# Tile 0's first output piece moved inside tile 1's last weight chunks, and one weight chunk's cast and matmuls reordered, in a bag-of-words MLP

**Profile.** One profiled execution on the slowest core, in us unless ns is written; L12 is line 12 of the kernel. 1 busy time (PEld: TensorE's weight loads), 2 busy tenths in 40 slices (PEclk: granted clock), 3 DMA queues, 4 the chain that ended last, 5 costly groups with the idle time before them and its releaser, 6 DMA issues.

```text
span 45.3 us, 958 instructions; the slowest of 8 cores (44.7 to 45.3 us)
## 1 busy us (share of the span) xinstructions
PE 37.9 (84%) x392; PEld 31.2 (69%) x392; DVE 28.3 (62%) x66; ACT 22.2 (49%) x29; POOL 0.7 (2%) x6
## 2 busy tenths in 40 slices
PE   0699995699999999699999999999999999991000
PEld 0578883695959998488888888888867867790000
DVE  0029999999999969959999790982021044463000
ACT  3700503199999999999945809710035035000000
POOL 3200000000000000000000000000000000000000
PEclk9999999999999999999999999999999999999999
DMA  0289979710027899899999989840000000335300
GB/s 0 65 186 253 136 195 325 242 76 14 0 29 163 220 278 343 264 293 271 235 351 293 235 294 338 317 176 22 0 0 0 0 0 0 136 122 191 117 0 0
DMA packets 2978, 7.00 MB, mean 154 GB/s; under 512 B 442, under 2 KB 1182, under 8 KB 2974
## 3 DMA queue, kind: packets, MB, share of 16 engines
q1 hardware_dynamic: 2974, 6.95, 53.8%
HBM read 6.31 MB, written 0.64 MB: 153 GB/s over the span
## 4 chain that ended last, share of the span: by engine, by line
PE 59%; DVE 22%; DMA 5%; ACT 3%; issue 1%; DVEq 0%
PE h_ps L385 37%; DVE codes L277 12%; PE counts L401 8%; PE counts L358 7%; DMA x_sb<-x_t 5%; DVE planes L261 4%; ACT hits L192 3%; PE h_ps L372 3%; PE counts L394 2%; PE h_ps L401 1%; PE h_ps L379 1%; DVE index L234 1%; DVE wrap L240 1%; DVE place L256 1%; DVE y_sb L307 1%
## 5 line engine op out<-in xcount | busy, mean ns | idle before, releaser
L385 PE MATMUL h_ps<-w_parts,hits 128*128 128x512 f32 x72 | 17.1, 393 | 0.4 <-ACT hits L192 0.4
L385 PEld LDWEIGHTS h_ps<-w_parts,hits 128*128 128x128 f32 x72 | 13.4, 189 | 3.2 <-ACT hits L192 0.6
L186 ACT ACTIVATE w_parts<-w_raw 128x1024 fp32r<-128x1024 f32 (+1 forms) x11 | 10.5, 986 | 7.7 <-DMA w_raw<-w_lanes 7.7
L292 DVE TENSOR_TENSOR w_parts<-w_raw,w_parts 128x1024 fp32r<-128x1024 f32 (+1 forms) x11 | 12.0, 1126 | 2.3 <-ACT w_parts L186 2.3
L192 ACT ACTIVATE hits<-counts 128x960 fp32r<-128x960 f32 (+1 forms) x11 | 8.8, 893 | 1.1 <-PE counts L358 1.0
L358 PEld LDWEIGHTS counts<-codes 100*128 100x128 fp8e4 x256 | 6.8, 95 | 2.3 <-DVE codes L277 2.1
L340 PE MATMUL h_ps<-ident 128*128 128x256 f32 x22 | 7.0, 473 | 1.5 <-POOL ident L179 1.5
L358 PE MATMUL counts<-codes 100*128 100x40 fp8e4 x256 | 7.3, 179 | 1.2 <-DVE codes L277 0.9
L277 DVE TENSOR_SCALAR codes<-planes 100x288 int32<-100x288 int32 (+6 forms) x32 | 8.1, 336 | 0.0
L340 PEld LDWEIGHTS h_ps<-ident 128*128 128x128 f32 x22 | 5.0, 241 | 2.4 <-POOL ident L179 1.5
L300 DVE TENSOR_TENSOR h_sb<-h_ps,h_sb 128x128 f32<-128x128 f32 x4 | 1.0, 286 | 5.5 <-ACT h_sb L197 5.5
(11 more groups left out here) (23 smaller groups left out, 9.6 us busy)
## 6 DMA issues: line engine op xcount, KB each, us to landing
w_raw<-w_lanes SPq DMA_DIRECT2D x9, 512.0 KB, 7.8
w_sb<-w_t SPq DMA_DIRECT2D x1, 625.0 KB, 10.8
w_raw<-w_lanes SPq DMA_DIRECT2D x2, 256.0 KB, 4.7
b_sb<-b SPq DMA_DIRECT2D x1, 312.5 KB, 10.7
y<-y_sb SPq DMA_DIRECT2D x2, 82.5 KB, 3.3
y<-y_sb SPq DMA_DIRECT2D x1, 162.5 KB, 2.2
y<-y_sb SPq DMA_DIRECT2D x1, 150.0 KB, 2.3
y<-y_sb SPq DMA_DIRECT2D x1, 147.5 KB, 2.7
```

The source lines that it names most:

```text
L186: nc.scalar.activation(high_of(c), landed_of(c), ACT.Copy).then_inc(high_made, 1)
L292: nc.vector.tensor_tensor(low_of(c), landed_of(c), high_of(c).bitcast(fp32), ALU.subtract).then_inc(low_made, 1)
L385: last = nc.tensor.matmul(h_ps[:, t, :], hits[:, t, k, :], w1_parts[:, k, :, :].rearrange("p a d -> p (a d)"), start=(k == 0), stop=(k == ...
```

**Old kernel.**

| | before |
|---|---|
| median of 3 runs | 47.23 us |
| profiled execution's own time | 47.12 us |
| its span, slowest core (all: 44.7 to 45.3) | 45.3 us |
| PE busy | 37.9 us (84%) |
| DVE busy | 28.3 us (62%) |
| ACT busy | 22.2 us (49%) |
| granted clock, lowest core | 0.983 |
| DMA, mean | 154 GB/s |

**Task.**

```python
# B rows, M = 100 indices each, vocabulary N = 5000, D = 256, C = 625
bipr = jnp.zeros((b, n + 1), jnp.float32)
bipr = bipr.at[jnp.arange(b)[:, None], x].set(1.0)   # multi-hot: each index counts once
bipr = bipr[:, :-1]
h = bipr @ W1.T + b1
y = h @ W2.T + b2
```

**Modification.** Three things are reordered. On ScalarE, chunk 2's cast goes behind tile 1's first two signs, and the last, short sign goes to VectorE. On TensorE, chunk 2's highs of tile 0 go behind tile 1's counts, with one warming matmul where they stood. At the end, tile 0's transposes and its first piece of y are put between half chunks of tile 1's last two chunks, tile 1's transposes between the halves of tile 0's second piece; b1 is added half by ScalarE and half by VectorE, each half with its own semaphore; and tile 1's columns are stored in two pieces (340, 285) where there were three (295, 165, 165).

```diff
@@ -53,11 +53,11 @@
     BUFS = 3
 
     CODED = [[(0, 3 * GR), (3 * GR, P)], [(0, 2 * GR), (2 * GR, P)]]
-    CUTS = [[0, 300, C], [0, 295, 460, C]]
+    CUTS = [[0, 300, C], [0, 340, C]]
     PIECES = [(t, cuts[i], cuts[i + 1]) for t, cuts in enumerate(CUTS) for i in range(len(cuts) - 1)]
 
 
-    SIGN_DVE = [2 * GROUPS - 3]
+    SIGN_DVE = [2 * GROUPS - 3, 2 * GROUPS - 1]
     W_FIRST = 4
 
     ctx = ExitStack()
@@ -106,7 +106,7 @@
         high_copied = sem("high_copied")
         h_ready = sem("h_ready")
         ht_done = sem("ht_done")
-        ht_ready = sem("ht_ready")
+        ht_ready = [sem(f"ht_ready{c}") for c in range(DC)]
         y_done = sem("y_done")
         y_ready = sem("y_ready")
         stored = sem("stored")
@@ -198,17 +198,18 @@
 
             def add_b1(t):
                 act.wait_ge(b1_landed, 16)
-                for c in range(DC):
-                    act.wait_ge(ht_done, DC * t + c + 1)
-                    nc.scalar.activation(ht_sb[:, t, c, :], ht_bank(t, c), ACT.Identity,
-                                         bias=b1_sb[:, c:c + 1]).then_inc(ht_ready, 1)
+                act.wait_ge(ht_done, DC * t + 1)
+                nc.scalar.activation(ht_sb[:, t, 0, :], ht_bank(t, 0), ACT.Identity,
+                                     bias=b1_sb[:, 0:1]).then_inc(ht_ready[0], 1)
 
             split_high(0)
             split_high(1)
             for n in range(GROUPS):
                 sign(n)
+            sign(GROUPS)
+            sign(GROUPS + 1)
             split_high(2)
-            for n in range(GROUPS, 2 * GROUPS):
+            for n in range(GROUPS + 2, 2 * GROUPS):
                 if n not in SIGN_DVE:
                     sign(n)
             for c in range(3, NCH):
@@ -300,6 +301,13 @@
                     nc.vector.tensor_tensor(half, h_ps[:, t, D + c * P:D + (c + 1) * P], half,
                                             ALU.add).then_inc(h_ready, 1)
 
+            def add_b1(t):
+
+                dve.wait_ge(b1_landed, 16)
+                dve.wait_ge(ht_done, DC * t + DC)
+                nc.vector.tensor_scalar(ht_sb[:, t, 1, :], ht_bank(t, 1), b1_sb[:, 1:2], None,
+                                        ALU.add).then_inc(ht_ready[1], 1)
+
             def add_b2(n):
                 t, first, last = PIECES[n]
                 dve.wait_ge(b2_landed, 16)
@@ -328,8 +336,11 @@
             for c in range(2, NCH):
                 split_low(c)
             add_low(0)
+            add_b1(0)
+            add_b2(0)
             add_low(1)
-            for n in range(len(PIECES)):
+            add_b1(1)
+            for n in range(1, len(PIECES)):
                 add_b2(n)
 
         @block.tensor
@@ -379,28 +390,33 @@
                     nc.tensor.matmul(h_ps[:, t, D:2 * D], hits[:, t, k, :], w1_parts[:, k, 1, :],
                                      start=False, stop=False, skip_group_check=True)
 
-            def first_layer(t, c):
+            def first_layer(t, c, part=slice(None)):
                 pe.wait_ge(low_made, c + 1)
-                for k in range(CUT[c], CUT[c + 1]):
+                for k in range(CUT[c], CUT[c + 1])[part]:
                     last = nc.tensor.matmul(h_ps[:, t, :], hits[:, t, k, :],
                                             w1_parts[:, k, :, :].rearrange("p a d -> p (a d)"),
                                             start=(k == 0), stop=(k == KT - 1), skip_group_check=True)
-                if c == NCH - 1:
+                if k == KT - 1:
                     last.then_inc(first_done, 1)
 
-            def transposes(t):
+            def transpose(t, c):
+                pe.wait_ge(h_ready, DC * t + c + 1)
+                nc.tensor.transpose(ht_bank(t, c), h_sb[:, t, c * P:(c + 1) * P], ident[:, :]).then_inc(ht_done, 1)
+
+            def half_piece(n, c, a=0, b=None):
+
+                t, first, last = PIECES[n]
+                b = last - first if b is None else b
+                pe.wait_ge(w2_landed, 16)
+                pe.wait_ge(ht_ready[c], t + 1)
+                mm = nc.tensor.matmul(y_bank(n)[:, a:b], ht_sb[:, t, c, :], w2_sb[:, c, first + a:first + b],
+                                      start=(c == 0), stop=(c == DC - 1), skip_group_check=True)
+                if c == DC - 1 and b == last - first:
+                    mm.then_inc(y_done, 1)
+
+            def second_layer(n):
                 for c in range(DC):
-                    pe.wait_ge(h_ready, DC * t + c + 1)
-                    nc.tensor.transpose(ht_bank(t, c), h_sb[:, t, c * P:(c + 1) * P], ident[:, :]).then_inc(ht_done, 1)
-
-            def second_layer(n):
-                t, first, last = PIECES[n]
-                pe.wait_ge(w2_landed, 16)
-                pe.wait_ge(ht_ready, DC * (t + 1))
-                for c in range(DC):
-                    mm = nc.tensor.matmul(y_bank(n), ht_sb[:, t, c, :], w2_sb[:, c, first:last],
-                                          start=(c == 0), stop=(c == DC - 1))
-                mm.then_inc(y_done, 1)
+                    half_piece(n, c)
 
             pe.wait_ge(ident_made, 2)
             keep_warm(9, 1)
@@ -413,10 +429,12 @@
             count(GROUPS)
             count(GROUPS + 1)
             wait_signs(0)
-            for c in range(3):
-                high_layer(0, c)
+            high_layer(0, 0)
+            high_layer(0, 1)
+            keep_warm(1)
             for n in range(GROUPS + 2, 2 * GROUPS):
                 count(n)
+            high_layer(0, 2)
             low_layer(0, 0)
             low_layer(0, 1)
             wait_signs(1)
@@ -430,12 +448,19 @@
             for c in range(LAST, NCH):
                 first_layer(0, c)
             first_layer(1, LAST)
-            transposes(0)
-            for c in range(LAST + 1, NCH):
-                first_layer(1, c)
+            first_layer(1, LAST + 1, slice(0, CHUNK // 2))
+            transpose(0, 0)
+            transpose(0, 1)
+            first_layer(1, LAST + 1, slice(CHUNK // 2, CHUNK))
+            first_layer(1, LAST + 2, slice(0, CHUNK // 2))
             second_layer(0)
-            transposes(1)
-            for n in range(1, len(PIECES)):
+            first_layer(1, LAST + 2, slice(CHUNK // 2, CHUNK))
+            half_piece(1, 0)
+            half_piece(1, 1, 0, 160)
+            transpose(1, 0)
+            half_piece(1, 1, 160)
+            transpose(1, 1)
+            for n in range(2, len(PIECES)):
                 second_layer(n)
```

**Predicted.** The prediction took TensorE to bound the kernel, with time changed only by its idle time, added work, or what follows its last matmul. To 47.23 us it added 0.15 at the end and 0.05 in the middle: 47.4 us, range 46.9 to 47.8.

**Effect.** Run time went down by 0.91%.

| | before | after |
|---|---|---|
| median of 20 runs | 47.37 us | 46.89 us (46.65 to 47.56) |
| ratio | | 0.9909, 95% interval 0.9887 to 0.9932 |
| profiled execution's own time | 47.12 us | 46.79 us |
| span of the slowest core (all) | 45.3 us (44.7 to 45.3) | 45.0 us (44.3 to 45.0) |
| granted clock, lowest core | 0.983 | 0.992 |

The change takes 0.43 us off (0.9%), where 0.2 us more was forecast. Medians are of all runs, while ratios, and the gains worked out from them, leave out the runs that fell in the slower state, so the two can differ by some 0.3%. The last two lines of the table already tell the story: VectorE comes to its last add 0.3 us later, and the last store lands 0.8 us sooner after its issue.

The account below looks back on a forecast made before the run.

Parts of the forecast that it names:

- the relief: Stores at the kernel's end: with two larger ones, not three piled up behind 40.4 us, last data could land 0.3 us earlier.
- the faster side: Last data 0.3 us earlier at the end, middle gaining 0.15 us: 46.8 us; faster by over 1% had chance 0.13.
- the steps given: Around chunk 2: ScalarE's third sign near 17.45 us, then 0.2 us counts, 0.58 us highs, 0.5 us lows.

**Why the prediction was wrong.**

The forecast was 47.4 us, 0.2 us slower; the kernel became 0.43 us faster, 46.89 us, just below the lower end of the range (46.9 to 47.8 us). The gain stayed within 1%, which had a chance of 0.71, but it is clear of noise and on the other side.

**The main cause.** The last stores land sooner. Before, three stores were issued within 1.0 us and the last landed 2.9 to 3.5 us after its issue; after, with tile 1's columns stored in two pieces (340 and 285) and not three (295, 165, 165), the last two are 0.9 us apart and the last lands after 2.0 to 2.6 us. The last store is issued some 0.45 us later and lands 0.8 us sooner after that, which leaves about the 0.43 us measured. With only the cut changed, the kernel took 0.9945 of the time before; with only the cut taken back out of the kernel after, it took 1.0077. With the last two pieces of the kernel before stored by one transfer, and nothing else changed, it took 46.55 us against 47.28 us. With the middle one of the three stores left out, the equally small last store landed after 2.1 us (3.15 us in the trace of the kernel before, which was taken apart from this one), so its size is not what makes it slow. With tile 1 cut 460 and 165, two stores only 0.4 us apart, the landing was 2.6 us and the time that of before (0.9999), so one store fewer is not enough either. On one chip and with the same bytes, the last store landed 0.6 us behind its last byte with two stores 0.9 us apart, 1.2 us with two stores 0.4 us apart, and 1.5 to 1.6 us with three stores within 1.0 us: what counts is how closely the stores follow each other.

**The step that failed: the end behind TensorE.** The prediction priced it as bytes over bandwidth: last store issued 0.1 us later, 60 KB more at 250 GB/s, less something for fewer queued stores, so +0.15 us. The bytes cost about that: the last byte moved 1.4 us after the issue and no longer 1.25 us. But the time behind the last byte was treated as fixed, and it is not: before, the DMA engines were at 0.00 from 42.75 us on, and the landing came near 45.0 us, 2.2 us later; over the eight cores this wait fell from 1.7 to 2.3 us (median 1.9) to 0.7 to 1.2 us (median 0.95). Both kernels write the same 312.5 KB there, so it is not the bytes.

The Trainium skill, DMA: Bandwidth & Descriptors, section Anatomy of one DMA, written there for a DMA issued by GpSimd, puts most of a transfer's fixed cost of about 2 us into the write receipt of the target memory, heaviest for HBM, the chip's main memory. The trace before agrees that most of the wait lies behind the last byte (1.9 of 3.15 us); after, it is 0.95 of 2.35 us, under half. The same page, in section Latency and other measured facts, has this cost fall with lighter HBM load; whether that is what happened here no run shows, as none measured the memory itself. The clue stood in the profile before: 150 KB landed in 2.3 us and 82.5 KB in 3.3 us. The prediction saw that the stores piled up, but priced the relief at 0.3 us at most and gave the faster side little chance; it is 0.8 us of landing (3.15 to 2.35).

**The second step that failed: the new order at the end costs nothing.** The prediction said that the old order had no idle time there and that TensorE still ends near 41.0 us. Both halves missed: on the slowest core TensorE ends at 41.44 us and no longer 41.01 us, 0.3 us of it from the new order. Tile 0's transposes had waited 0.2 us (0.42 us in the chain before, 0.22 us after). And tile 1's transposes, moved behind 160 columns of a split piece, left only 165 columns and a transpose to cover ScalarE's add of b1 and its signals; TensorE waits, and the stretch behind tile 1's last 512-column matmul grows by 0.54 us. Net, the last add starts 0.3 us later. With three pieces the kernel with the new order took 47.20 us and the one with the old order 46.87 us; with two pieces the ratios to the kernel before were 0.9898 and 0.9852, the same way, with intervals that overlap. The change would have gained some 0.2 to 0.3 us more without it. The chain that must be covered, a transpose of 0.32 us, an add of 0.38 us and 0.2 us of signals, 0.9 us in all, was not in the prediction's sum.

**What held.** The part around chunk 2, where a cast and four matmuls were moved and one warming matmul added: the removed wait for signs is filled by the warming matmul and by the third sign behind ScalarE's cast. Forecast +0.05 us; alone it took 46.87 us against 46.91 us, a ratio of 0.9989 with an interval that holds 1. The forecast that tile 1's 512-column matmuls start up to 0.1 us later came true as well (18.90 us against 18.83 us on one core), but by luck in part: the steps given (17.45 us, then 0.2, 0.58 and 0.5 us) add up to 18.73 us and not to 18.8 to 18.95 us. On that core the third sign ended at 17.53 us, the last short counts took 0.14 us of signal and 0.35 us, and the lows ended at 19.07 us, overlapping what follows them.

**Open.** The cut gained 0.26 us on one chip, and with the part around chunk 2, worth nothing by itself, 0.70 us on another. Landing with three pieces was 2.8 us on the first and 3.15 us in the trace of the kernel before, which may explain part; no trace of the kernel before was taken beside the experiments. Whether the crowding is among one core's own stores or among those of eight cores that write at the same time was not tried, and why closer stores wait longer behind their last byte is not shown.

**What to carry to other kernels.**

At the end of a kernel, read how long each last store takes from issue to landing, not only when its data stop moving: here the last of stores half a microsecond apart took up to 1 us longer to land than the last of stores a microsecond apart, so the finest cut of the output was not the fastest end. Where the last two pieces are computed apart, they can still be stored together: that did as well as the coarser cut with the old order at the end (ratios 0.9835 and 0.9852). When matmuls are put between a transpose and what needs it, add up transpose, the other engine's work and both signals (here about 0.9 us) and check that the columns in between cover that.

**What the runs showed of the hardware that was not expected.**

- The time from issue to landing grew with how closely stores followed each other: in the kernel before 2.7, 3.1 and 3.5 us for stores of 147.5, 82.5 and 82.5 KB issued at 40.48, 40.90 and 41.46 us, while a 162.5 KB store, 1.45 us behind the one ahead of it, landed in 2.2 us.
- The time from the last byte to the landing, median of eight cores, on one chip and with the same bytes: 0.6 us with the last two stores 0.9 us apart, 1.2 us with them 0.4 us apart, 1.5 to 1.6 us with three stores 0.4 and 0.56 us apart. From the issue of the last store to its last byte it was 1.2 to 1.5 us in all of them.
- The issuing engine is busy 0.33 to 0.43 us with each of these stores, so a store that is ready less than that behind another is itself issued later, by 0.15 us with tile 1 cut 460 and 165.
- The first counts of a core start 5.3 us behind its first index operation, but on two of the eight cores of the kernel after 5.6 to 5.7 us. There TensorE's own warming matmuls end the chain, and no longer VectorE's codes:

```profile
1.52 7.04 PE h_ps L351 x18
8.55 0.22 PE h_ps L354 x2
8.78 0.61 PE counts L369 x24
```

  It shows on one to three cores in several of the other kernels too, those that keep the code ahead of the signs as it was among them, and on none in the trace of before. It moves that core's whole timeline by 0.1 to 0.5 us, and its cause stays open.
